# The second attention of a two-layer kernel, looped over pairs of key/value groups

**Profile.** One profiled execution on the slowest core, in us unless ns is written; L12 is line 12 of the kernel. 1 busy time (PEld: TensorE's weight loads), 2 busy tenths in 40 slices (PEclk: granted clock), 3 DMA queues, 4 the chain that ended last, 5 costly groups with the idle time before them and its releaser, 6 DMA issues.

```text
span 1647.8 us, 25128 instructions
## 1 busy us (share of the span) xinstructions
PE 1581.9 (96%) x8824; PEld 1350.9 (82%) x8824; DVE 1079.4 (66%) x1882; ACT 792.5 (48%) x1578; POOL 447.8 (27%) x313
## 2 busy tenths in 40 slices
PE   6999999999999999997999997999999999989998
PEld 5788878888788888885788887998998999877887
DVE  5687667766677667777523327778778878784232
ACT  3455445545455445554333334555555554545443
POOL 3121111211121111111344443544544554420000
PEclk9999999999999999999999997999999999999999
DMA  5000100000000000000133331201111110002222
GB/s 187 2 25 26 39 28 26 27 28 25 16 26 27 26 26 26 20 14 7 58 96 96 106 97 47 65 26 51 51 38 38 51 50 20 16 10 61 70 74 83
DMA packets 102481, 74.46 MB, mean 45 GB/s; under 512 B 33904, under 2 KB 89200, under 8 KB 102384
## 3 DMA queue, kind: packets, MB, share of 16 engines
q1 hardware_dynamic: 102384, 73.23, 14.9%
HBM read 71.12 MB, written 2.10 MB: 44 GB/s over the span
## 4 chain that ended last, share of the span: by engine, by line
PE 56%; issue 23%; DVE 9%; POOL 8%; ACT 3%; DMA 0%; POOLq 0%; SPq 0%; DVEq 0%; ACTq 0%
PE bank_a L442 13%; PE bank_s L442 7%; PE bank_o L442 5%; PE bank_t L1010 5%; PE bank_t L1259 3%; POOL wq_lo L914 3%; PE bank_b L442 3%; PE bank_s L484 3%; PE bank_b L546 2%; PE bank_t L519 2%; PE bank_t L546 2%; PE bank_s L1213 2%; PE bank_t L1248 2%; PE bank_b L1010 1%; DVE q1T_lo L1499 1%
## 5 line engine op out<-in xcount | busy, mean ns | idle before, releaser
L933 POOL TENSOR_TENSOR prob<-prob,ones 128x256 f32<-128x256 f32 x64 | 39.3, 615 | 623.1 <-ACT prob L691 623.1
L691 ACT ACTIVATE prob<-bank_s,nmax 128x320 f32<-128x320 f32 x256 | 133.0, 525 | 130.3 <-DVE nmax L808 130.3
L442 PE MATMUL bank_a<-xT_hi,wq_hi 128*128 128x512 f32 (+1 forms) x512 | 181.1, 354 | 1.1 <-DVE qT_lo L818 1.1
L442 PE MATMUL bank_a<-xT_hi,wq_lo 128*128 128x512 f32 (+1 forms) x512 | 174.4, 341 | 0.0
L442 PE MATMUL bank_a<-xT_lo,wq_hi 128*128 128x512 f32 (+1 forms) x512 | 173.7, 339 | 0.0
L737 ACT ACTIVATE pT_hi<-bank_t 128x512 fp32r<-128x512 f32 x188 | 106.1, 597 | 108.0 <-PE bank_t L519 103.2
L808 DVE TENSOR_REDUCE nmax<-bank_s 128x1 f32<-128x320 f32 x256 | 115.7, 486 | 32.1 <-PE bank_s L484 32.1
L519 PEld LDWEIGHTS bank_t<-ident,prob 128*128 128x128 f32 x752 | 90.2, 142 | 25.0 <-issue 7.0
L519 PE MATMUL bank_t<-ident,prob 128*128 128x128 f32 x752 | 105.2, 276 | 5.6 <-issue 4.8
L836 DVE SCALAR_TENSOR_TENSOR x_sb<-bank_b,gain,x_sb 128x512 f32<-128x512 f32 x128 | 95.2, 744 | 19.3 <-PE bank_b L546 19.2
L442 PEld LDWEIGHTS bank_a<-xT_hi,wq_lo 128*128 128x128 f32 x512 | 96.9, 189 | 12.1
(11 more groups left out here) (253 smaller groups left out, 4742.6 us busy)
## 6 DMA issues: line engine op xcount, KB each, us to landing
stage<-in_wq SPq DMA_DIRECT2D x16, 512.0 KB, 3.7
stage<-in_wo SPq DMA_DIRECT2D x16, 512.0 KB, 3.3
stage<-in_wq1T SPq DMA_DIRECT2D x16, 512.0 KB, 3.6
stage<-in_wo1T SPq DMA_DIRECT2D x16, 512.0 KB, 3.5
stage<-in_wg0T SPq DMA_DIRECT2D x22, 256.0 KB, 2.9
stage<-in_wu0T SPq DMA_DIRECT2D x22, 256.0 KB, 3.3
stage<-in_wd0T SPq DMA_DIRECT2D x22, 256.0 KB, 3.4
stage<-in_wg1T SPq DMA_DIRECT2D x28, 128.0 KB, 2.3
```

Source lines behind the costliest of these rows:

```text
L442: mm = pe.matmul(out_ap, a(c), b(c), start=first and c == chunks[0] and n == 0, stop=last and c == chunks[-1] and n == len(passes) - 1)
L691: ac.activation(prob[:, i % 2, j, 0:KVL0], bank_s[j % 2][:, 0:KVL0], ACT.Exp, bias=nmax[:, j:j + 1], accum_out=rsum[:, i % 2, j:j + 1]).th ...
```

**Timings so far.**

- median of three runs: 1647.91 us
- profiled execution: its own time, its span: 1649.68 us, 1647.8 us
- busy share of the span, TensorE / VectorE / ScalarE / GpSimd: 96% / 66% / 48% / 27%
- mean granted TensorE clock: 0.987
- instructions: 25128

**Computes.**

```python
def _L1_xattn_ref(hidden_states, cross_attention_states, attention_mask, q_proj_w, k_proj_w, v_proj_w, o_proj_w, q_norm_w, k_norm_w):
    ...
    q = rmsnorm(q, q_norm_w)
    k = jnp.repeat(k, n_rep, axis=1)
    v = jnp.repeat(v, n_rep, axis=1)
    k = rmsnorm(k, k_norm_w)
    scale = 1.0 / np.sqrt(HEAD_DIM)
    scores = jnp.einsum('bhqd,bhkd->bhqk', q, k) * scale + attention_mask
    attn = jax.nn.softmax(scores.astype(jnp.float32), axis=-1).astype(q.dtype)
    out = jnp.einsum('bhqk,bhkd->bhqd', attn, v)
    ...
x = x + jnp.tanh(g_xattn[0]) * _L0_xattn_ref(_layernorm(x, axis=-1), ctx_4096, ...)
x = x + jnp.tanh(g_ffn[0]) * _L0_ffn_ref(_layernorm(x, axis=-1), ...)
x = x + jnp.tanh(g_xattn[1]) * _L1_xattn_ref(_layernorm(x, axis=-1), ctx_4096, mask_1x1xSxS2_ff0, ...)
x = x + jnp.tanh(g_ffn[1]) * _L1_ffn_ref(_layernorm(x, axis=-1), ...)
```

**Patch.** The loop goes over pairs of KV groups: three rounds of eight units and eight unrolled ones. The key rows of both groups of a pair come from one set of 24 matmuls with twice the columns, so key weights and value weights of a pair are loaded and split as two buffers. A unit's list holds the normalization for unit i + 1, the scores and the softmax up to the exponent for unit i + 2, and the query projection for unit i + 3. Key rows, values and transposed keys of a later group go through the bank of the probability transposes (bank_t[0]) and not through bank_o, which the transposed squares use. The splits of the first weights stand in the last three steps of the first FFN. The maximum is subtracted on VectorE right behind the maximum itself; it was on VectorE before, as a function of its own.

```diff
-        wkv1_lo = sb(r1, "wkv1_lo", [P, 2, KC, HD], F32R)
-        k1 = sb(r1, "k1", [P, BATCH, 2, CTX], F32R)
+        wk1_hi = sb(r1, "wk1_hi", [P, 2, KC, HD], F32R)
+        wk1_lo = sb(r1, "wk1_lo", [P, 2, KC, HD], F32R)
+        wv1_hi = sb(r1, "wv1_hi", [P, 2, KC, HD], F32R)
+        wv1_lo = sb(r1, "wv1_lo", [P, 2, KC, HD], F32R)
+        k1 = sb(r1, "k1", [P, 2, BATCH, 2, CTX], F32R)
...
+                if n == 0 and ms == total - 3:
+                    ac_wkv1(ac, 0, wk1_hi)
+                if n == 0 and ms == total - 2:
+                    ac_wq1(ac, 0, 0, 0)
+                    ac_wq1(ac, 0, 0, 1)
+                if n == 0 and ms == total - 1:
+                    ac_wkv1(ac, 1, wv1_hi)
+                    ac_wo1(ac, 0, 0, 0)
+                    ac_wo1(ac, 0, 0, 1)
...
+                if n == 0 and ms == total - 3:
+                    po_wkv(po, wk1_hi, wk1_lo, b_wkv_hi, b_wkv_lo, 1)
+                if n == 0 and ms == total - 2:
+                    po_wq1(po, 0, 0, 0)
+                    po_wq1(po, 0, 0, 1)
+                if n == 0 and ms == total - 1:
+                    po_wkv(po, wv1_hi, wv1_lo, b_wkv_hi, b_wkv_lo, 2)
+                    po_wo1(po, 0, 0, 0)
+                    po_wo1(po, 0, 0, 1)
...
-        UNITS1 = BATCH
+        UNITS1 = 2 * BATCH
+        WK_UNIT, WV_UNIT = 0, 3
+        KROW_UNIT, KT_UNITS, V1_UNITS = 2, (4, 6), (1, 5)
...
-        def pe_p1T(pe, j, i):
-            pe.wait_ge(b_norm, j * UNITS1 + i + 1)
+        def pe_p1T(pe, jj, i, last):
+            pe.wait_ge(b_norm, nth(jj, i) + 1)
+            if i - 1 in V1_UNITS and not (last and i > BATCH):
+                pe.wait_ge(b_vlo, 2 * group(jj, i + 3) + 2)
+            if i - 1 == KROW_UNIT and not last:
+                pe.wait_ge(b_krs, jj + 2)
+            if i - 1 in KT_UNITS and not last:
+                pe.wait_ge(b_klo, 2 * jj + 3 + KT_UNITS.index(i - 1))
...
-        def pe_krow(pe, g, first=False):
-            pe.wait_ge(b_wkv_lo, g + 1)
-            if not first:
-                pe.wait_ge(b_klo, g)
+        def pe_krow(pe, pair, bank):
+            pe.wait_ge(b_wkv_lo, 2 * pair + 1)
             for c in range(2):
-                mm = project(pe, kv1_bank[:, c * HD:(c + 1) * HD],
+                mm = project(pe, bank[:, c * 2 * HD:(c + 1) * 2 * HD],
                              (lambda k: cT_hi[:, k, c * P:(c + 1) * P], lambda k: cT_lo[:, k, c * P:(c + 1) * P]),
-                             (lambda k: wkv1_hi[:, 0, k, :], lambda k: wkv1_lo[:, 0, k, :]))
+                             (lambda k: wk1_hi[:, :, k, :], lambda k: wk1_lo[:, :, k, :]))
             mm.then_inc(b_kr, 1)
...
-        def pe_unit1(pe, j, i, last):
-            next1, next2 = not (last and i + 1 >= UNITS1), not (last and i + 2 >= UNITS1)
-            pe_p1T(pe, j, i)
-            if next1:
-                pe_s1(pe, j, i + 1, 0)
-                if i == 2 and not last:
-                    pe.wait_ge(b_vlo, (j + 2) * 2)
-                pe.wait_ge(b_ss, j * (2 * UNITS1) + 2 * i + 3)
-                pe_sqT(pe, j, i + 1, 1)
-                pe_s1(pe, j, i + 1, 1)
-            if next2:
-                pe_vw(pe, j, i // 2 + 1, i % 2 * 2)
-            pe_o1(pe, j, i, 0)
-            if last and i >= 2:
-                if i == 3:
+        def pe_unit1(pe, jj, i, last):
+            ahead2, ahead3 = not (last and i + 2 >= UNITS1), not (last and i + 3 >= UNITS1)
+            pe_p1T(pe, jj, i, last)
+            if ahead2:
+                pe_s1(pe, jj, i + 2, 0)
+                pe_sqT(pe, jj, i + 2, 1)
+                pe_s1(pe, jj, i + 2, 1)
+                pe_vw(pe, jj, i // 2 + 1, i % 2 * 2)
+            pe_o1(pe, jj, i, 0)
+            if last and i >= 6:
+                if i == 7:
                     pe.wait_ge(l_lo, 3 * NT + 2)
-                pe_ln(pe, 3, i - 2, ln3_banks)
-            if i in (1, 2) and not last:
-                pe.wait_ge(b_ss, j * (2 * UNITS1) + 2 * i + 4)
-                (pe_krow, pe_kT)[i - 1](pe, j + 1)
-            if next2:
-                pe_q1(pe, j, i + 2, 0)
-            pe_o1(pe, j, i, 1)
-            if next2:
-                pe_vw(pe, j, i // 2 + 1, i % 2 * 2 + 1)
-                pe.wait_ge(b_ss, j * (2 * UNITS1) + 2 * i + 4)
-                if i == 1 and not last:
-                    pe.wait_ge(b_krs, j + 2)
-                if i == 2:
-                    pe.wait_ge(b_klo, j + 2)
-                pe_sqT(pe, j, i + 2, 0)
-                pe_q1(pe, j, i + 2, 1)
-            if i == 1 and not last:
-                pe.wait_ge(b_ss, j * (2 * UNITS1) + 2 * i + 5)
-                pe_v1(pe, j + 1)
+                pe_ln(pe, 3, i - 6, ln3_banks)
+            if i == V1_UNITS[0]:
+                pe_v1(pe, 2 * jj + 1, 1, t1_bank)
+            if not last:
+                if i == V1_UNITS[1]:
+                    pe_v1(pe, 2 * jj + 2, 0, t1_bank)
+                if i == KROW_UNIT:
+                    pe_krow(pe, jj + 1, t1_bank)
+                if i in KT_UNITS:
+                    pe_kT(pe, jj + 1, KT_UNITS.index(i), t1_bank)
+            if ahead3:
+                pe_q1(pe, jj, i + 3, 0)
+            pe_o1(pe, jj, i, 1)
+            if ahead2:
+                pe_vw(pe, jj, i // 2 + 1, i % 2 * 2 + 1)
+            if ahead3:
+                pe_sqT(pe, jj, i + 3, 0)
+                pe_q1(pe, jj, i + 3, 1)
 
         def pe_attn1(pe):
...
-        def ve_log_max(ve, j, i):
-            n = j * UNITS1 + i + 1
-            ve.wait_ge(b_mask, n)
+        def ve_log_max(ve, jj, i):
+            ve.wait_ge(b_mask, nth(jj, i) + 1)
             ve.tensor_reduce(mx1[:, :], logit[:, :, :], AX_X, ALU.max).then_inc(b_max, 1)
-
-        def ve_log_sub(ve, j, i):
-            ve.wait_ge(b_max, j * UNITS1 + i + 1)
+            ve.wait_ge(b_max, nth(jj, i) + 1)
             ve.tensor_tensor(logit[:, :, :], logit[:, :, :], wide(mx1[:, :], CTX), ALU.subtract).then_inc(b_sub, 1)
 
...
-        def ve_unit1(ve, j, i, last):
-            next1, next2 = not (last and i + 1 >= UNITS1), not (last and i + 2 >= UNITS1)
-            ve_p1T(ve, j, i)
-            if last and i >= 2:
-                ve_ln_norm(ve, 3, i - 2)
-            if next1:
-                ve_ss(ve, j, i + 1, 1)
-                if i == 2 and not last:
-                    ve_knorm(ve, j + 1)
-                ve_log_add(ve, j, i + 1)
-                ve_log_rms(ve, j, i + 1)
-            ve_add1(ve, j, i, 0)
-            if next2:
-                ve_vw(ve, j, i // 2 + 1, i % 2 * 2)
-            if last and i >= 2:
-                ve_ln_lo(ve, 3, i - 2, ln3_banks)
-            if i in (1, 2) and not last:
-                ve_kv1(ve, 2 * i - 2, j + 1)
-            if next1:
-                ve_log_max(ve, j, i + 1)
-                ve_log_sub(ve, j, i + 1)
-            if next2:
-                ve_q1(ve, j, i + 2, 0)
-            if next1:
-                ve_rec1(ve, j, i + 1)
-            if next2:
-                ve_ss(ve, j, i + 2, 0)
-            ve_add1(ve, j, i, 1)
-            if next2:
-                ve_vw(ve, j, i // 2 + 1, i % 2 * 2 + 1)
-            if last and i in (1, 2):
-                ve_ln_stats(ve, 3, i - 1, lambda t: x_after[3](ve, t))
-            if next2:
-                ve_q1(ve, j, i + 2, 1)
-            if i == 1 and not last:
-                ve_kv1(ve, 1, j + 1)
...
+        def ve_unit1(ve, jj, i, last):
+            ahead2, ahead3 = not (last and i + 2 >= UNITS1), not (last and i + 3 >= UNITS1)
+            ve_p1T(ve, jj, i)
+            if last and i >= 6:
+                ve_ln_norm(ve, 3, i - 6)
+            if ahead2:
+                ve_ss(ve, jj, i + 2, 1)
+            if not (last and i + 1 >= UNITS1):
+                ve_rec1(ve, jj, i + 1)
+            if ahead2:
+                ve_log_add(ve, jj, i + 2)
+            ve_add1(ve, jj, i, 0)
+            if last and i >= 6:
+                ve_ln_lo(ve, 3, i - 6, ln3_banks)
+            if ahead2:
+                ve_log_rms(ve, jj, i + 2)
+                ve_vw(ve, jj, i // 2 + 1, i % 2 * 2)
+            if not last:
+                if i == KROW_UNIT:
+                    ve_kss(ve, jj + 1)
+                if i == KROW_UNIT + 1:
+                    ve_knorm(ve, jj + 1)
+                if i in KT_UNITS:
+                    ve_kT(ve, jj + 1, KT_UNITS.index(i), t1_bank)
+            if ahead3:
+                ve_q1(ve, jj, i + 3, 0)
+            ve_add1(ve, jj, i, 1)
+            if ahead3:
+                ve_ss(ve, jj, i + 3, 0)
+            if ahead2:
+                ve_log_max(ve, jj, i + 2)
+                ve_vw(ve, jj, i // 2 + 1, i % 2 * 2 + 1)
+            if i == V1_UNITS[0]:
+                ve_v1(ve, 2 * jj + 1, t1_bank)
+            if i == V1_UNITS[1] and not last:
+                ve_v1(ve, 2 * jj + 2, t1_bank)
+            if last and i in (5, 6):
+                ve_ln_stats(ve, 3, i - 5, lambda t: x_after[3](ve, t))
+            if ahead3:
+                ve_q1(ve, jj, i + 3, 1)
...
```

(141 more changed lines are left out.)

348 lines of the change are left out of this document (170 added, 178 removed).

**Forecast.** TensorE was taken to set the attention loop's pace. Savings of 9.5 (key rows), 5 (waits), 5 (start) and 4 (end) sum to 23.5 us, giving 1624 us, range 1613 to 1635.

**After the run.** Run time stayed within half a per cent, down by 0.46%.

The changed kernel takes 1639.9 us (median of five runs, 1637.31 to 1640.62) against 1646.94 us before (five runs, 1645.24 to 1649.34): 0.9954 of the time, 95% interval 0.9939 to 0.9968. The forecast was 1624 us; about a third of the forecast gain is there.

What follows compares the result with a forecast made beforehand.

Steps and rivals of the forecast that it cites:

- Key rows, forecast 9.5 us: Attention loop: one wide matmul set replaces two narrow ones, saving TensorE 2.4 us per pair, 9.5 us over four pairs.
- Waits in the loop, forecast 5 us saved: Attention loop: with the softmax two units ahead, TensorE's waits for normalized probabilities should go, about 5 us over the stage.
- the first kind: TensorE's loop waits for normalized probabilities, 3.1 us in 300, 0.6 us once per group; claimed to go.
- the second: TensorE's loop waits for the low part of the queries, 2.4 us in 300; claimed to stay.
- a rival of 1 us in each of 32 units: VectorE's order in the loop delays TensorE, and gains at waits and seams fail: 1665 us; chance of slower 0.03.
- The start, forecast 5 us: Prologue, where TensorE idles 4.25 and 4.33 us in two 15 us windows: earlier weight splits and deeper lead save 5 us.
- The end, forecast 4 us saved: End of the attention stage, where TensorE idles 5.7 of 13 us: earlier weight splits and a deeper lead save 4 us.
- a round of four units for 57 us: Attention loop: one round, one KV group, takes 57 us, with TensorE busy for 55.78 of them.
- the maximum's subtraction: Softmax in the attention loop: already on VectorE before the change, so given no term in the sum.

**Why the forecast of 1624 us was wrong.**

The forecast was faster, by 23.5 us, with 1635 us as the upper end of its range; the kernel became faster by 7.0 us, 1646.94 to 1639.9. The main cause of the gain is the one set of wide matmuls for key rows. The main cause of the shortfall is new waits of TensorE for VectorE, and the larger of them is one of order: VectorE takes its list in order, and the change put the low part of the values, and with it the bank that TensorE needs next, behind a maximum for a unit two ahead. With those two steps swapped, and nothing else changed, the kernel took 1632.63 us in place of 1639.9. Term by term:

1. Key rows, forecast 9.5 us: right. The term is one set of 24 matmuls with 256 columns (2.89 us) per pair of groups in place of two sets with 128 columns (2.63 us each). With the narrow sets put back alone, a pair of groups took 118.8 us in place of 116.3 and the kernel 1647.6 us. So without this term the change would have been worth nothing.

2. Waits in the loop, forecast 5 us saved: this step failed. The forecast said that "with the softmax two units ahead the first kind should go" and "the second stays". The first kind, the wait for normalized probabilities, did go. But in 300 us of the loop TensorE waits 10.8 us where it waited 5.5: 6.5 us for the low part of the values, 1.3 us once per group, and 4.3 us, in place of 2.4, for the low part of the queries. From the first transposes of probabilities to those of unit 29 (of units 0 to 31) the time fell by 5.3 us, 426.8 to 421.5, while TensorE's work there fell by 10.0 us, counted in matmuls at the pace above; so the waits cost about 4.6 us more than before. The forecast did look at VectorE's new order, but priced it as a rival of 1 us in each of 32 units for "the low part of the values' weights and of the queries"; it didn't follow the list to the values, nor see that they now share a bank with the transposes of the probabilities.

   There are two new waits, each with its own cause, and both causes are shown. The wait for the values is one of order, as the swap above shows. The longer wait for the queries, 1.0 us once per pair, is a collision: VectorE's normalization of the key rows, 128x512 values, took 2.93 us while GpSimd's split of the value weights ran beside it, and 0.69 us when that split started later; this alone took a pair from 116.3 to 115.4 us. Both repairs together bring the pair to 113.3 us, the sum of TensorE's work with its usual waits of 0.2 us, and the kernel to 1631.22 us. VectorE's load is not the cause in the loop: with its maximum moved into its idle time, the mask added earlier and the split of the value weights started later, it is busy for 251 of 300 us, against 238 in the changed kernel, and the pair takes the same 113.3 us (1630.27 us).

3. The start, forecast 5 us: 4.7 us came, but the forecast gave no working for its figure, so part of the match is luck. From the last matmul of the first FFN to the first transposes of probabilities takes 42.3 us in place of 38.1, with 8.9 us more of TensorE's work in it (a third query projection, and scores and squares for a second unit). TensorE's idle time there fell only from 8.7 to 5.8 us; the rest fits the granted clock, 0.92 there in place of 0.86, which the forecast didn't count on. The weight splits made during the FFN's last steps carry the idle time: with them put back behind the FFN it was 9.0 us again, and the kernel took 1643.75 us, 3.9 us more. The forecast had this cause.

4. The end, forecast 4 us saved: this failed too, and the end became about 2.3 us longer. From unit 29's transposes to the second FFN it is 29.0 us in place of 35.1, but 8.4 us of TensorE's work that stood there is done earlier now: the last unit's query projection (48 matmuls with 256 columns), 16 matmuls of scores and 8 transposes of squares. (Another profiled execution of the changed kernel took 30.1 us here.) TensorE idles 8.4 us there, about as long as before (8.0), and the granted clock is 0.82 in place of 0.90. The wait for the last normalized probabilities, 3.6 us before, went as forecast; in its place TensorE waits 7.1 us for the low part of the transposed probabilities, where it waited 1.4 us before. Two other orders of VectorE's last steps left the time the same (1631.13 against 1631.22 us, 1632.53 against 1630.27 us), and with the maximum left out TensorE still waited 6.8 us there. That TensorE has nothing else to do beside units 6 and 7 of the last round, with the lead used up, is what the trace suggests; it is not shown, since putting other work into the gap, the second FFN's first matmuls for example, wasn't tried.

Together, 9.5 less 4.6 plus 4.7 less 2.3 is 7.3 us, which is what the stage lost in the two profiled executions; the medians moved by 7.0. Against the forecast the waits in the loop are 9.6 us short and the end 6.3. The last three terms are what is left of each stretch's time after its work is counted, so this sum tells where the time went and proves no cause.

A reading of the forecast was off without bearing on its sum: it took a round of four units for 57 us, the length of the window that it read, while a pair of groups took 117.3 us before, so a round took 58.6.

The forecast left the maximum's subtraction out of its sum, since it was on VectorE before and after; that it adds nothing by itself wasn't tested. Where it stands makes a large difference. Moved ahead alone, so that VectorE waits for a mask that GpSimd adds only after a 2.4 us split, the kernel took 1655.26 us; with the mask ahead of the split, 1633.14 us.

**What to carry to other kernels.**

When work moves to another place, follow each engine's list in order and ask of every step what the engine that sets the pace waits for behind it; a busy share of 80% says nothing of it, and two moves in the lists were worth 8.7 us here, more than the change itself. A bank shared with the next unit's work turns a step that nobody hurried for into one on the critical path. Take a deeper lead's gain at the start only after subtracting what the end loses: 4.7 us came at the start here and 2.3 us went at the end, where the last units have less beside them.

**What the runs showed of the hardware.**

Two operations of VectorE with both inputs in SBUF did not share with a GpSimd operation, they waited for it. The normalization of the key rows started 0.03 us behind a 2.40 us split and took 2.93 us, in each of the three rounds, and 0.69 us without the split, nearly the sum of the two. The subtraction of the maximum, 0.69 us otherwise, took up to 2.15 us beside a split in the kernel before. The Trainium skill, SBUF — State Buffer, section "Who interferes with whom", says that a VectorE instruction with two SBUF inputs contends with a GpSimd instruction that reads SBUF, that the ports they share are an exclusive lock, and that the order of issue decides which one blocks; the trace agrees, 2.24 us being added to 0.69 where 2.37 us of the split were left. VectorE's operations with one input in PSUM kept their time beside such a split (0.69 us for the low part of the queries beside a 2.41 us split of output weights).

Here matmuls of 128 columns go hardly faster than those of 256: 2.63 and 2.89 us for 24 in the chain of before, and 2.5 us per pair in the experiment that undid the pairing. The Trainium skill, TensorE: Matmul & The Clock Gate, section "Back-to-back issue gap", says that the spacing in a stream is set by the weight load and the matmul together; no run here separates the two, and its 81 ns for 128 columns are below the 110 ns of these float32 passes, so the measurement decides.

Behind the wait of 4.48 us at the end TensorE's 512-column matmuls start 0.43 us apart and not 0.23, the pace of the lower of its two levels (1.2 and 2.4 GHz), and the window of 35 us around it has a granted clock of 0.85. Six such matmuls 10 us ahead, the six right behind the wait, and the starts of two of these (start us, us, what):

```profile
1448.70 1.37 PE bank_t L1302 x6
1458.70 2.93 PE bank_t L1302 x6
```

```profile
1459.29 0.63 PE L1302 MATMUL bank_t<-vw_lo,p1T_hi 128*128 128x512 f32 x1
1459.72 0.63 PE L1302 MATMUL bank_t<-vw_hi,p1T_lo 128*128 128x512 f32 x1
```

So this wait cost more than its own length.
